# Sixteen feed-forward tiles written out on every engine in place of a loop over tiles 2 to 13

## The chip, the cores and the metric

The kernel runs on one core of a Trainium2 chip. The metric is the device time of one execution in microseconds (us). The core has five engines that run their own instruction streams and meet at semaphores: TensorE (PE in the profile; its weight loads stand as PEld), VectorE (DVE), ScalarE (ACT), GpSimd (POOL) and SyncE (SP), which issues the DMAs. Each engine has a sequencer that reads instructions, does register arithmetic, branches and waits by itself, and hands the rest to the engine; in the profile such work stands under a name with a q (DVEq, PEldq).

## The reference

Two layers work on `x` of 32 sequences of 256 tokens with 128 channels. In each layer a condition vector gives shifts, scales and gates; a normalised and modulated `x` goes through an attention with 16 heads, is gated and added, and then through a feed-forward, which is gated and added too. Layer 0's feed-forward is a set of experts. The change is in layer 1's feed-forward, which computes for each token:

```
h = silu(x W1 * s1) * (x W2 * s2)        # 128 -> 512
h = gelu(h H1 * t1)                       # 512 -> 512
h = gelu(h H2 * t2)                       # 512 -> 512
out = h W3 * s3                           # 512 -> 128
x = x + gb * out
```

The weight matrices are ternary (-1, 0, 1), with one scale per output channel.

## The kernel before

All of `x` stays on the chip in a tile `X`. The program runs one stage after the other: set-up, layer 0's attention, the experts, layer 1's attention, and layer 1's feed-forward (`ffn_1`, about the last 360 us). The last two stages exist in two variants each. A flag that the kernel computes from its data chooses one: `either` loads the flag into a register on each engine, branches to the one or the other, and jumps over the second when the first has run (lines 3080 and 3081). In the feed-forward the flag says whether the weights are exact in a short format; the variant `exact` (the argument `split` is true) runs here, and `full` (`split` is false) stands behind it and is jumped over at the very end.

The feed-forward takes tokens in 16 tiles of 512 (`NT` is 16). Values are kept transposed, channels on partitions. In the variant `exact` each value is split into a rounded part `hi` and a rest `lo`, and each product is two matmuls with the same weights, one for `hi` and one for `lo` (line 2825). A step `n` on PE does, in this order: the first 512 x 512 product of tile n (`hidden(1, n, ...)`, four blocks `m` of 4 x 2 matmuls), the two gate products of tile n + 1 (`gates`), with the last product of tile n - 1 (`last_layer`) and the transposes of tile n + 2 (`turn`, line 2683) after block 1, and the second 512 x 512 product of tile n (`hidden(2, n, ...)`), with the transposes of tile n - 1's output back to tokens (`turn_back`, line 2872) after block 1. That makes 88 matmuls of 512 columns and 8 transposes per step.

The other engines follow in orders written out by hand. ACT: the two Gelus, each computed twice, as `full` and as `hi` (lines 2914 and 2917), the tanh of the gate (2908) and `high`, the rounding of the gate's result (2902). DVE: statistics and normalisation of tile n + 2 (2648 to 2674), the gate's two multiplications (2981 and 2986), `modulate` (2692 and 2697), the scaling of the output `y_out` (2994), the residual (3000), and half of the `lo` parts of the inner layers (2785). POOL: the other `lo` parts and two small operations of the normalisation. SP stores each finished tile. Before the Gelu's result of block m may be overwritten in its PSUM bank, PE waits in `hidden` for the `hi` part of block m - 2.

The function `stepped_tiles` sets the order of the steps on every engine: steps 0 and 1 are written out, steps 2 to 13 are one hardware loop with the tile's number in a register, and steps 14 and 15 are written out. In the loop, semaphore counts such as `n * KH + (m + 1)` and the addresses of the tile's columns in `X`, `modcol` and `out_scale` (`col`, `tile`, `tiles`) are worked out from the register by the sequencer of each engine; in the steps written out they are constants in the instructions. There is no barrier between the steps.

Of the kernel before, what the change touches and what calls it, by code (L numbers as in the profile page):

```python
# [2601 lines left out]
NT = B * T // FT  # L2602
# [124 lines left out]
def ffn_1(nc, ctx, dram, sbuf, psum, split, opening):  # L2727
# [63 lines left out]
        return bank[2 + 2 * (m % 2)], bank[3 + 2 * (m % 2)]  # L2791

    def stepped_tiles(eng, step):
        step(0)
        step(1)
        with eng.Fori(2, NT - 2) as n:
            step(n)
        step(NT - 2)
        step(NT - 1)

    def sync(sp):
        def store(n):
            sp.wait_ge(x_done, n + 1)
            dst = dram["out"]
            dst = dst[:, bass.ds(n * FTT, FTT), :] if not isinstance(n, int) else dst[:, n * FTT:(n + 1) * FTT, :]
            sp.dma_start(dst, tiles(n)).then_inc(dram["out_stored"], 16)

        stepped_tiles(sp, store)

        sp.wait_ge(dram["out_stored"], 16 * NT)  # L2810

    def tensor(pe):
# [78 lines left out]
        for m in range(KH):  # L2891
            gates(0, m)
        stepped_tiles(pe, step)
        last_layer(NT - 1)
        turn_back(NT - 1)

    def scalar(act):
# [43 lines left out]
        if split:  # L2941
            high(0, KH - 1)
        stepped_tiles(act, step)

    def gpsimd(pool):
# [293 lines left out]
```

## Time and profile before

| | us |
|---|---|
| median of 3 runs (lowest, highest) | 1302.71 (1302.66, 1304.25) |
| the profiled execution | 1303.03 |
| its span, first to last instruction | 1301.1 |
| TensorE's granted clock, mean over the span | 0.972 |

| engine | busy us | share of the span | instructions |
|---|---|---|---|
| PE | 1212.8 | 93% | 13717 |
| PEld | 808.6 | 62% | 13717 |
| DVE | 1047.7 | 81% | 2935 |
| ACT | 929.9 | 71% | 1338 |
| POOL | 575.0 | 44% | 793 |

The busy time of PE counts matmuls as pipelined, so a busy PE is not PE at its peak. Register, branch and semaphore instructions are not counted as busy on any engine. In the rows further down, a stretch is given by its start and end in us from the start of the span; x96 is the number of instructions in it. In a timeline, a bracket such as [1.36 <-PE psum_all L2825] says how long the engine was idle before the instruction and what released it.

### The profile page before, as it was taken

What the parts mean: (1) busy time and instruction counts of PE and PEld (TensorE: products, weight loads), DVE (VectorE), ACT (ScalarE), POOL (GpSimd) and SP (SyncE); (2) the same over time, 40 slices, a digit from 0 to 9 for tenths busy, and PEclk for the clock granted to TensorE, in tenths of its full rate; (3) what the DMA queues carried; (4) which work ended last, traced back from release to release, by engine and by line L of the source; (5) the groups of instructions that cost most, each with busy time, mean ns of one, the idle gap of its engine ahead of it and who ended that gap; (6) DMA issues with size and microseconds to landing.
All of it is one profiled execution on the core that took longest, in us unless ns stands there. A gap on an engine that the chain in (4) does not pass through costs nothing.

```text
span 1301.1 us, 37745 instructions
## 1 busy us (share of the span) xinstructions
PE 1212.8 (93%) x13717; PEld 808.6 (62%) x13717; DVE 1047.7 (81%) x2935; ACT 929.9 (71%) x1338; POOL 575.0 (44%) x793
## 2 busy tenths in 40 slices
PE   3899999999997899996999999999789999999998
PEld 2555555555544667775555555555368787878776
DVE  5899999999967787757899999999557777777763
ACT  0699999999993565542788888888557666766765
POOL 2455555555522243323343333334146566565653
PEclk6799999999999999998999999999979999999999
DMA  4311111111002122102100000000000000000000
GB/s 142 144 34 39 38 40 36 38 37 39 26 10 58 46 57 59 44 19 78 35 14 16 17 14 16 17 15 14 8 0 10 8 16 8 16 16 8 16 8 26
DMA packets 48040, 41.68 MB, mean 32 GB/s; under 512 B 5376, under 2 KB 46688, under 8 KB 47360
## 3 DMA queue, kind: packets, MB, share of 16 engines
q1 hardware_dynamic: 47872, 39.45, 10.7%
q8 instruction: 104, 1.70, 0.5%
q14 instruction: 64, 0.52, 0.1%
HBM read 35.09 MB, written 4.34 MB: 30 GB/s over the span
## 4 chain that ended last, share of the span: by engine, by line
PE 48%; DVE 3%; issue 1%; ACT 0%; POOL 0%; ACTq 0%; DVEq 0%; POOLq 0%
PE psum_all L2825 25%; PE psum_all L2356 9%; PE psum_all L2342 4%; PE psum_all L2123 2%; PE psum_all L2382 1%; PE psum_all L2319 1%; PE psum_all L2328 1%; PE psum_all L2368 1%; PE psum_all L2309 1%; PE psum_all L2872 1%; PE psum_all L2374 1%; PE psum_all L2683 1%; PE psum_all L2115 0%; DVE ffn_gated L2981 0%; DVE ffn_xhat L2674 0%
## 5 line engine op out<-in xcount | busy, mean ns | idle before, releaser
L2443 ACT ACTIVATE a_probs<-psum_all 128x1024 f32<-128x1024 f32 x256 | 248.2, 1022 | 67.6 <-PE psum_all L2342 67.6
L2825 PE MATMUL psum_all<-ffn_hi,weights_r 128*128 128x512 f32 x704 | 284.8, 405 | 9.3 <-issue 4.1
L688 ACT ACTIVATE probs<-psum_all,biases 128x1024 f32<-128x1024 f32 x256 | 270.5, 1114 | 26.0 <-PE psum_all L594 26.0
L2825 PE MATMUL psum_all<-ffn_lo,weights_r 128*128 128x512 f32 x704 | 278.3, 395 | 0.0
L2785 POOL TENSOR_TENSOR ffn_lo<-ffn_full,ffn_hi 128x512 fp32r<-128x512 f32 x143 | 186.8, 1314 | 135.2 <-ACT ffn_hi L2902 98.7
L2825 PEld LDWEIGHTS psum_all<-ffn_hi,weights_r 128*128 128x128 f32 x704 | 134.3, 191 | 50.8 <-issue 9.9
L2825 PEld LDWEIGHTS psum_all<-ffn_lo,weights_r 128*128 128x128 f32 x704 | 134.5, 191 | 25.9
L607 PE MATMUL psum_all<-probs,vpad 128*32 128x257 f32 x2048 | 138.9, 389 | 0.3 <-ACT probs L688 0.3
L2356 PE MATMUL psum_all<-a_probs,vpad 128*32 128x256 f32 x2048 | 137.5, 386 | 0.6 <-DVE a_sums L2521 0.6
L2914 ACT ACTIVATE ffn_full<-psum_all,scales 128x512 f32<-128x512 f32 x128 | 88.4, 690 | 68.3 <-PE psum_all L2825 68.2
L2785 DVE TENSOR_TENSOR ffn_lo<-ffn_full,ffn_hi 128x512 fp32r<-128x512 f32 x64 | 55.1, 862 | 80.4 <-ACT ffn_hi L2917 80.4
L718 POOL TENSOR_TENSOR a_stack<-a_stack,a_ones 128x512 f16<-128x512 f16 x32 | 36.7, 1146 | 122.8 <-DVE a_stack L807 122.8
L2917 ACT ACTIVATE ffn_hi<-psum_all,scales 128x512 fp32r<-128x512 f32 x128 | 87.4, 683 | 0.0
L607 PEld LDWEIGHTS psum_all<-probs,vpad 128*32 128x32 f32 x2048 | 53.7, 109 | 50.3 <-issue 21.6
L2356 PEld LDWEIGHTS psum_all<-a_probs,vpad 128*32 128x32 f32 x2048 | 53.5, 109 | 50.1 <-issue 27.3
L2130 POOL TENSOR_TENSOR a_vareps<-a_moments,eps 128x2 f32<-128x2 f32 x32 | 6.3, 197 | 176.8 <-DVE a_moments L2157 176.8
L594 PE MATMUL psum_all<-a_qT,a_kT 32*128 32x256 f16 x1024 | 74.2, 275 | 9.4 <-ACT probs L688 8.1
L2902 ACT CAST ffn_hi<-ffn_full 128x512 fp32r<-128x512 f32 x64 | 39.7, 620 | 38.1 <-DVE ffn_full L2986 38.1
L2342 PE MATMUL psum_all<-a_qT,a_kT 32*128 32x256 f16 x1024 | 63.0, 274 | 1.8 <-DVE a_qT L2516 1.0
L2908 ACT ACTIVATE ffn_tanh<-psum_all,scales 128x512 f32<-128x512 f32 x64 | 43.6, 690 | 10.5 <-PE psum_all L2825 9.9
L2981 DVE SCALAR_TENSOR_TENSOR ffn_gated<-ffn_tanh,psum_all 128x512 f32<-128x512 f32 x64 | 43.6, 681 | 8.5 <-ACT ffn_tanh L2908 8.5
L2986 DVE SCALAR_TENSOR_TENSOR ffn_full<-psum_all,scales,ffn_gated 128x512 f32<-128x512 f32 x64 | 48.1, 751 | 2.3
(232 smaller groups left out, 2620.4 us busy)
## 6 DMA issues: line engine op xcount, KB each, us to landing
a_mod_gate<-modulation_table SPq DMA_DIRECT2D x64, 128.0 KB, 2.9
X<-in_x SPq DMA_DIRECT2D x32, 128.0 KB, 3.0
a_mod_norm<-modulation_table SPq DMA_DIRECT2D x32, 128.0 KB, 3.1
f<-in_f SPq DMA_DIRECT2D x2, 2048.0 KB, 10.2
e_mod_norm<-modulation_table SPq DMA_DIRECT2D x32, 128.0 KB, 3.1
out<-X SPq DMA_DIRECT2D x16, 256.0 KB, 2.3
e_gates<-modulation_table SPq DMA_DIRECT2D x32, 64.0 KB, 2.8
weights<-in_h SPq DMA_DIRECT2D x2, 1024.0 KB, 7.7
```

Source lines behind the costliest of these rows:

```text
L594: last = nc.tensor.matmul(SC[c % 2][:, (TT * r + kb) * T:(TT * r + kb + 1) * T], kT[p][rows, g, kb * P:(kb + 1) * P], qT[p][rows, g, :], s ...
L607: last = nc.tensor.matmul(PO[32 * r:32 * r + 32, :], vpad[p][:, kb, G * r + g, :], probs[:, (2 * g + r // 2) % 4, r % 2, kb, 0:UNIT], star ...
L688: nc.scalar.activation(probs[:, c % 4, :, :, 0:T].rearrange("p r k q -> p (r k) q"), SC[c % 2].rearrange("p (a q) -> p a q", q=T), ACT.Tan ...
L2342: last = nc.tensor.matmul(SC[c % 2][:, (TT * r + kb) * T:(TT * r + kb + 1) * T], kT[p][rows, g, kb * P:(kb + 1) * P], qT[p][rows, g, :], s ...
L2356: last = nc.tensor.matmul(PO[32 * r:32 * r + 32, s * T:(s + 1) * T], vpad[p][:, kb, G * r + g, :], probs[:, (2 * g + r // 2) % 4, r % 2, k ...
L2443: nc.scalar.activation(probs[:, c % 4, :, :, :].rearrange("p r k q -> p (r k q)"), SC[c % 2], ACT.Exp, scale=float(np.float32(1.0) / np.sq ...
L2785: subtract(lo[layer][:, k, :], full[layer][:, k, :], hi[layer][:, k, :].bitcast(F32), ALU.subtract).then_inc(done[layer], 1)
L2825: ins = nc.tensor.matmul(dst, weights[:, w0:w0 + P], part[layer][:, k, :], start=first and i == 0, stop=last and i == len(parts) - 1)
L2908: nc.scalar.activation(tanh[:, m % 2, :], pair(m)[0], ACT.Tanh, scale=scales[:, 0, m:m + 1]).then_inc(tanh_done, 1)
L2914: nc.scalar.activation(full[layer + 1][:, m, :], bank[m % 2], ACT.Gelu, scale=scales[:, 1 + layer, m:m + 1]).then_inc(full_done[layer + 1], 1)
L2917: nc.scalar.activation(hi[layer + 1][:, m, :], bank[m % 2], ACT.Gelu, scale=scales[:, 1 + layer, m:m + 1]).then_inc(hi_done[layer + 1], 1)
L2986: nc.vector.scalar_tensor_tensor(out=full[1][:, m, :], in0=pair(m)[1], scalar=scales[:, 1, m:m + 1], in1=gated[:, m % 2, :], op0=ALU.mult, ...
```

## The change

`stepped_tiles` calls the step once for each of the 16 tiles with a constant number, on all five engines and in both variants. What each step does, and the order of the steps and of their instructions, stay as they are.

```
     def stepped_tiles(eng, step):
-        step(0)
-        step(1)
-        with eng.Fori(2, NT - 2) as n:
+        for n in range(NT):
             step(n)
-        step(NT - 2)
-        step(NT - 1)
```

Where `n` is a constant, semaphore counts and addresses are constants too, so the register instructions of the loop body, the counter and the branch back are not emitted; the code of the twelve steps is emitted twelve times. `ffn_1` is called for `full` and for `exact`, so both grow.

## Rows read from the trace of the kernel before

**Rows 1.** The page, busy us (share of the span) and instructions of each engine.
```profile
PE 1212.8 (93%) x13717; PEld 808.6 (62%) x13717; DVE 1047.7 (81%) x2935; ACT 929.9 (71%) x1338; POOL 575.0 (44%) x793
```

**Rows 2.** Windows from one `turn` to the next: length, busy PE, PEld, DVE, ACT, POOL, clock.
```profile
988.41:1009.52 21.11, 21.11 (x97) 17.18 (x96) 15.82 (x32) 14.86 (x24) 13.02 (x11) 1.00 0.05 14
1009.52:1030.88 21.36, 21.36 (x97) 17.07 (x96) 15.92 (x33) 14.84 (x24) 12.97 (x11) 1.00 0.04 12
...
sum 256.10, PE 256.10 PEld 204.99 DVE 190.93 ACT 178.11 POOL 155.79; mean PE 21.34 PEld 17.08 DVE 15.91 ACT 14.84 POOL 12.98
```

**Rows 3.** Windows from the `turn_back` of step 1 to that of step 2.
```profile
994.50:1015.67 21.17, 21.17 (x98) 17.18 (x97) 15.62 (x32) 14.86 (x24) 13.03 (x11) 1.00 0.05 14
```

**Rows 4.** Waits of PE's weight loads, 988.41 to 1250.64: us in total, times, longest.
```profile
PEld psum_all L2825 <- DVE ffn_full L2986: 4.6, 13, 0.4
PEld psum_all L2825 <- ACT ffn_hi L2917: 3.8, 11, 0.3
```

**Rows 5.** Timeline of PE's weight loads behind `turn_back` in step 1: start, us, instruction.
```profile
996.34 0.19 PEld L2825 LDWEIGHTS psum_all<-ffn_lo,weights_r 128*128 128x128 f32 x1
...
996.80 0.19 PEld L2825 LDWEIGHTS psum_all<-ffn_lo,weights_r 128*128 128x128 f32 x1
```

**Rows 6.** Timeline of the same weight loads in step 4.
```profile
1060.21 0.19 PEld L2825 LDWEIGHTS psum_all<-ffn_lo,weights_r 128*128 128x128 f32 x1
1060.74 0.19 PEld L2825 LDWEIGHTS psum_all<-ffn_hi,weights_r 128*128 128x128 f32 x1 [0.34 <-ACT ffn_hi L2917]
1060.85 0.19 PEld L2825 LDWEIGHTS psum_all<-ffn_lo,weights_r 128*128 128x128 f32 x1
```

**Rows 7.** Timeline of ACT: second Gelu of block 1, steps 1 and 4.
```profile
995.89 0.68 ACT L2917 ACTIVATE ffn_hi<-psum_all,scales 128x512 fp32r<-128x512 f32 x1
...
1060.01 0.68 ACT L2917 ACTIVATE ffn_hi<-psum_all,scales 128x512 fp32r<-128x512 f32 x1
```

**Rows 8.** Timeline of DVE: `modulate` in steps 1 and 4.
```profile
991.12 1.00 DVE L2692 TENSOR_SCALAR ffn_full<-psum_all,modcol 128x256 f32<-128x256 f32 x2 [1.36 <-PE psum_all L2825]
...
1055.24 1.00 DVE L2692 TENSOR_SCALAR ffn_full<-psum_all,modcol 128x256 f32<-128x256 f32 x2 [1.60 <-PE psum_all L2825]
```

**Rows 9.** Register work of line 2692, 988 to 1250: ns min/median/max, first and last start.
```profile
L2692 DVEq FUSED_REGOPS  x24: 99/99/117, 1012.3 to 1247.5; - x24
L2692 DVEq ALU_OP  x12: 40/40/40, 1012.4 to 1247.4; - x12
```

**Rows 10.** Line 2796, the loop: its branch on PE's sequencer.
```profile
L2796 PEldq COMPARE_BRANCH  x12: 76/208/233, 1018.2 to 1253.2; - x12
```

**Rows 11.** Waits of SP, 1200 to 1302.
```profile
SPq L3081 <- DMA out<-X: 2.0, 1, 2.0
```

**Rows 12.** DMA queues, 1009.5 to 1250, all that there are: packets, MB, share.
```profile
q1 hardware_dynamic: 5808, 2.88, 4.1%
```

**Rows 13.** DMA queues that bring instructions, 620 to 920, in layer 1's attention.
```profile
q8 instruction: 32, 0.52, 0.8%
q14 instruction: 15, 0.12, 0.1%
```

**Rows 14.** Waits of PE's weight loads in the same attention, 620 to 925: the largest.
```profile
PEld psum_all L2356 <- issue: 26.6, 125, 0.4
```

**Rows 15.** Line 3081, branches of `either` on PE and SP: ns min/median/max.
```profile
L3081 PEldq COMPARE_BRANCH  x4: 83/1874/3767, 608.9 to 1296.8; - x4
...
L3081 SPq COMPARE_BRANCH  x4: 33/42/53, 609.1 to 1300.7; - x4
```

**Rows 16.** Timeline of DVE: its last operation of the attention.
```profile
939.00 0.42 DVE L2537 TENSOR_TENSOR X<-X,psum_all 128x256 f32<-128x256 f32 x1 [1.70 <-PE psum_all L2382]
```

**Rows 17.** Line 3080, DVE's load of the feed-forward's flag: ns, start.
```profile
L3080 DVEq TENSOR_LOAD <-exact_weights x1: 326/326/326, 941.9 to 941.9; - x1
```

**Rows 18.** The chain that ended last, its last piece: start, us, what.
```profile
1297.53 0.69 DVE X L3000
```

**Rows 19.** Line 3149, SP's drain at the program's end: ns, start.
```profile
L3149 SPq DRAIN  x1: 7/7/7, 1300.8 to 1300.8; - x1
```

## The prediction

> **What bounds the kernel now.** The share of busy time comes first: TensorE (PE) is busy for 93% of the span [rows 1], an average over stages, so the stage of the change has to be read by itself. The stretches between the transposes of two successive tiles (one `turn` to the next) say what one step of the feed-forward costs. The stretch that opens in step 1, which is written out, takes 21.11 us; the next one, which opens in step 2, the first pass of the loop, takes 21.36, and PE is busy through all of it at a granted clock of 1.00, while VectorE (DVE) has 15.9 of 21.4 us to do and ScalarE (ACT) 14.8 [rows 2]. Twelve stretches sum to 256.10 us, so the eleven that open in a loop step average (256.10 - 21.11) / 11 = 21.36. So PE sets the pace, and the question is what PE loses inside a stretch that isn't multiplying. The list of waits answers: PE's weight loads wait for DVE's `ffn_full` 13 times (4.6 us in all) and for ACT's `ffn_hi` 11 times (3.8 us) [rows 4]. The first wait is in step 1 and in every loop step, the second in loop steps only.
>
> The place of the second wait shows in the weight loads behind `turn_back`. In step 1 they keep their pace, about 0.23 us from one to the next: 996.34 to 996.80, 0.46 us for two [rows 5]. In step 4, a loop step, the same two take from 1060.21 to 1060.85, 0.64 us, and the load at 1060.74 carries the wait for `ffn_hi` [rows 6]. That is the bank wait of `hidden(2, n, 3)`. ACT ends the `ffn_hi` concerned at 995.89 + 0.68 = 996.57 in step 1 and at 1060.01 + 0.68 = 1060.69 in step 4 [rows 7]; measured from each step's `turn` (988.41 and 1052.24, the latter 2 x 21.36 after 1009.52), 8.16 and 8.45 us, so ACT is 0.29 us later in the loop. It was made late by DVE: after PE's last gate product, DVE's `modulate` starts after 1.36 us of idleness in step 1 and after 1.60 us in step 4 [rows 8], 0.24 us later for the same release. What stands there in the loop and not in step 1 is address arithmetic on the tile's number: line 2692 has 24 fused register operations of 0.099 us and 12 of 0.040 on DVE's sequencer, one pair and one single per loop step [rows 9]. They can't run ahead of the wait that stands before them. The delay goes down the chain `modulate`, `y_out`, gates 2 and 3, ACT's `high` and second Gelu, and reaches PE.
>
> **The change, part by part.** (a) *The late `modulate`.* Twelve loop steps become steps like step 1. By the two pairs of weight loads the wait gives back 0.64 - 0.46 = 0.18 us a step; by the stretches from `turn` to `turn_back` to `turn`, 15.21 against 15.02 (1015.67 to 1030.88, 994.50 to 1009.52), 0.19. (b) *The first wait.* From `turn` to `turn_back` step 1 takes 994.50 - 988.41 = 6.09 us, step 2 takes 1015.67 - 1009.52 = 6.15 [rows 2, 3]: 0.06, because the register operations ahead of the first gate go too. (c) *Sum.* (a) and (b) together are 0.25 a step, 21.36 - 21.11, and both fall in all twelve steps: 12 x 0.25 = 3.0 us. What is late next is the wait for `ffn_full`, still there in step 1, and PE's own 88 wide products; nothing more is to be had from register work.
>
> (d) *The branch back.* On PE it takes 0.208 us [rows 10]; PE's sequencer runs it while queued products go on, and the stretches show no further stall. Removing it: nothing, and its price lies inside the 0.25 if it has one. Setting up the counter, once per engine: nothing, it is under step 1's last products. (e) *Stores.* SyncE's register work and branch go; a store of a finished tile is waited for by no engine before the end, so nothing. The queues get the same DMAs in the same order, and no wait is added.
>
> (f) *More instructions to fetch.* Between 1009.5 and 1250 us the only DMA queue that moves anything is the one of the tables and outputs [rows 12]: the loop needs no instruction fetch at all. Written out, each engine must fetch its steps. What that costs is not shown for this stage, so it is bounded from the layer-1 attention, which is straight code: 47 fetches in 300 us (32 of 16 KB, 15 of 8 KB) [rows 13], while the largest of the waits of PE's weight loads there that no data explains is 0.4 us, 125 times before one form of product [rows 14], which are far more than the fetches. From below the cost is nothing (fetches run beside work); from above it is a whole stall per fetch, taken in the rivals. I take nothing, the nearer row being 47 hidden fetches; the stretch 988.41 to 1009.52 is itself straight code on all engines in its first half.
>
> The Trainium skill (Runtime: NRT & Kernel Launch, section Instruction fetch mechanics) says that a taken branch whose target lies outside the loaded window stalls on a fetch, and prefers full unrolling for that reason. By that rule a loop too long for the window would lose 12 such stalls and the change would give more than 3.0 us; the trace shows that this loop is not such a one, since its edge takes 0.2 us and nothing is fetched. The same rule speaks against the change at the jump past the other variant, which grows too.
>
> (g) *The last jump.* Each engine ends by jumping over the other variant (`full`), which the change writes out as well. Of PE's four such jumps the longest takes 3.767 us, of SyncE's four 0.053 [rows 15]; and after DVE's jump at the end of attention (its last operation begins at 939.00) the next instruction comes at 941.9, some 2.8 us later [rows 16, 17]. At the end DVE's last operation starts at 1297.53 [rows 18] and SyncE, held by the last output (2.0 us), drains at 1300.8 [rows 11, 19]. A DVE jump that loses 2.8 us would end near 1300.4, under that cover; at PE's 3.7 it would stick out by some 0.5 us. I take 0 and keep 0.5.
>
> *The time.* The profiled execution took 1303.03 us (span 1301.1 and 1.9 around it). 1303.03 - 3.0 = 1300.0; the median of the runs is 0.32 lower, so 1302.71 - 3.0 = **1299.7**.
>
> **The rivals.**
> *No change, because step 1 is no model.* Step 0 still carries the start of the stage, where PE waits for its first tile, so in step 1 ACT and DVE may simply be ahead, and steps 2 to 13 would settle at 21.36 written out too. For: only one undisturbed straight stretch exists. Against: in step 1 DVE waits for PE (1.36 us idle) before `modulate`, so any lead is used up there; the 0.24 us arises after that. Time 1302.7. Chance 0.12.
> *The last jump on SyncE misses.* If the longer `full` puts SyncE's target out of reach, 2.8 to 3.7 us come after the last output with no cover: 1299.7 + 3 = 1302.5 to 1303.4, no change in sum. Against: SyncE's jump is 0.03 to 0.05 us in all four cases, and each store is one instruction. Chance 0.06. The rule of the Trainium skill on taken branches would allow such a miss; no row shows one on SyncE.
> *Fetching stalls the straight steps: slower.* An engine reaches the end of the code that it has before the next piece is there, and PE stands for it. One stall at DVE's 2.8 us gives back nearly all of the 3.0; from the second on the kernel is slower. At the density of the 8 KB fetches in attention (15 in 300 us) twelve steps (256 us) have about 13, so up to 13 x 2.8 = 36 us: 1336. Against: the hidden fetches there. With two to four stalls it is 1305 to 1311. Chance 0.08.
>
> **How the numbers follow.** The forecast has 0.74. Its own range is 12 x 0.18 = 2.2 (the weight loads alone, less 0.5 of a last jump gives 1.7) up to 3.5 (0.29 us of ACT's lead per step, if PE could use all of it), with a few tenths for the runs: 1299.0 to 1301.0. The range reaches up to the two cases of no change, and leaves the stalls out: 1298.8 to 1302.9. A change of 0.2% is 2.6 us, about what this kernel's runs can tell from none; the forecast lies 0.4 beyond that line, so some 0.7 of its chance is faster and the rest the same: faster 0.54, same 0.38 (0.20 of the forecast and the first two rivals), slower 0.08, the third.
>
> **What would show it.** Right: stretches from `turn` to `turn` of 21.1 us in all steps to 13; no wait of PE for `ffn_hi` from steps 2 to 13 in the list; `modulate` with 1.36 us of idleness; instruction fetches of 16 KB between 1010 and 1250 us with no gap on PE beside them; no register operations on lines 2692 and 2796. Wrong: steps that stay at 21.36 with the wait for `ffn_hi` in its place (first rival); a gap of several us on one engine next to an instruction fetch (third); an end in which SyncE's or DVE's drain comes more than 3 us after the last residual (second, and (g)). If the stretches fall below 21.0 the register work cost more than the rows show.

## The result and the profile after

In the first comparison the written-out kernel takes 1299.11 us (median of 7 runs, 1296.43 to 1300.99) and the kernel before 1303.03 (median of 7, 1301.61 to 1306.88): ratio 0.9966 [0.9952, 0.9980]. Applied to the 1302.71 us shown before, that is 1298.3, 1.4 us below the forecast of 1299.7 and 0.5 below the low end of its range. A second comparison on another occasion (below) gives 0.9977 [0.9963, 0.9991], which is 1299.7. Faster is right, and the size is right within what the runs tell; the time of the first comparison lies outside the range.

The profiled execution of after took 1298.31 us, 4.7 less than that of before. By the page PE's busy time is 5.0 us less, while DVE's and ACT's stay within 1 us and POOL's within 2 [rows 1]:

```profile
PE 1207.8 (93%) x13717; PEld 808.7 (62%) x13717; DVE 1046.9 (81%) x2935; ACT 929.8 (72%) x1338; POOL 573.2 (44%) x793
```

Windows of after from one `turn` to the next, as [rows 2] of before (length, then busy PE, PEld, DVE, ACT, POOL, granted clock). The first opens in step 1, the second and the third are the two longest, in steps 4 and 9; the sum is over twelve.

```profile
986.07:1007.16 21.09, 21.09 (x98) 17.21 (x97) 15.85 (x32) 14.85 (x24) 12.82 (x11) 1.00 0.05 14
...
1049.32:1070.62 21.30, 21.20 (x97) 17.21 (x96) 16.05 (x32) 14.85 (x24) 12.84 (x11) 1.00 0.05 14
...
1155.01:1176.42 21.41, 21.39 (x98) 17.14 (x97) 15.87 (x32) 14.83 (x24) 12.81 (x11) 1.00 0.05 13
...
sum 253.65, PE 253.52 PEld 206.45 DVE 190.18 ACT 178.13 POOL 153.93; mean PE 21.13 PEld 17.20 DVE 15.85 ACT 14.84 POOL 12.83
```

Ten of the twelve are 21.08 to 21.11, 21.09 in the mean, where the forecast has 21.11. Two are longer, by 0.21 and 0.32 us, and that was not forecast. PE's waits, as [rows 4]: the one for `ffn_full` stays, the one for `ffn_hi` went from 11 times to one, in the second long step.

```profile
PEld psum_all L2821 <- DVE ffn_full L2982: 4.3, 13, 0.5
PEld psum_all L2821 <- ACT ffn_hi L2913: 0.5, 1, 0.5
```

The chain of causes in step 5, one of the former loop steps. PE's weight loads behind `turn_back`, where [rows 6] had 0.64 us for two, take 0.46 (1078.77 to 1079.23), as in step 1:

```profile
1078.77 0.19 PEld L2821 LDWEIGHTS psum_all<-ffn_lo,weights_r 128*128 128x128 f32 x1
1079.06 0.19 PEld L2821 LDWEIGHTS psum_all<-ffn_hi,weights_r 128*128 128x128 f32 x1
1079.23 0.19 PEld L2821 LDWEIGHTS psum_all<-ffn_lo,weights_r 128*128 128x128 f32 x1
```

DVE's `modulate` in the same step starts after 1.36 us of idleness, no longer 1.60 [rows 8], and ACT's `ffn_hi` ends 5.45 us after that start (1078.33 + 0.68 - 1073.56), as in both steps of before (995.89 + 0.68 - 991.12, 1060.01 + 0.68 - 1055.24) [rows 7, 8]. ACT followed DVE, as the forecast read it. DVE's and ACT's timelines:

```profile
1073.56 0.99 DVE L2692 TENSOR_SCALAR ffn_full<-psum_all,modcol 128x256 f32<-128x256 f32 x2 [1.36 <-PE psum_all L2821]
```

```profile
1078.33 0.68 ACT L2913 ACTIVATE ffn_hi<-psum_all,scales 128x512 fp32r<-128x512 f32 x1
```

Where [rows 12] had no fetch of instructions, the queues of after from 985 to 1250 us bring twenty, ten of 16 KB and ten of 8 KB (packets, MB, share):

```profile
q8 instruction: 10, 0.16, 0.2%
q14 instruction: 10, 0.08, 0.1%
```

The end of after. The branches of line 3077 (ns min/median/max), as [rows 15], are as short on SP as before; the last residual, SP's wait for the last output and its drain answer to [rows 18, 11, 19]:

```profile
L3077 SPq COMPARE_BRANCH  x4: 33/36/45, 606.2 to 1295.8; - x4
...
L3077 PEldq COMPARE_BRANCH  x4: 87/1785/3851, 606.4 to 1292.0; - x4
```

```profile
1292.73 0.69 DVE X L2996
```

```profile
SPq L3077 <- DMA out<-X: 1.9, 1, 1.9
```

```profile
L3145 SPq DRAIN  x1: 51/51/51, 1296.2 to 1296.2; - x1
```

From the last residual's start to the drain it was 1300.8 - 1297.53 = 3.27 us, and is 1296.2 - 1292.73 = 3.47. SP's branch itself is short, but from it to the drain it was 0.1 us (1300.7 to 1300.8) [rows 15, 19], and is 0.4 (1295.8 to 1296.2). DVE's last branch and drain, first in before and then in after:

```profile
L3081 DVEq COMPARE_BRANCH  x4: 47/53/59, 608.9 to 1297.5; - x4
L3149 DVEq DRAIN  x1: 183/183/183, 1298.1 to 1298.1; - x1
```

```profile
L3077 DVEq COMPARE_BRANCH  x4: 47/53/66, 606.3 to 1292.7; - x4
L3145 DVEq DRAIN  x1: 73/73/73, 1295.5 to 1295.5; - x1
```

So DVE's way past the other variant went from 0.6 to 2.8 us, and still ends before SP drains.

**Where the 4.7 us came from.** Two windows, from the `turn_back` of step 1 to that of step 14 (thirteen steps, counted from its first weight load), in before and in after:

```profile
994.27:1271.67 277.40, 277.22 (x1245) 221.67 (x1244) 203.23 (x390) 193.07 (x313) 166.08 (x140) 1.00 0.04 12
```

```profile
992.16:1266.89 274.73, 274.44 (x1246) 223.21 (x1244) 202.35 (x390) 193.11 (x313) 164.24 (x140) 1.00 0.05 13
```

The steps give 277.40 - 274.73 = 2.67 us; the rest of the stage lost 0.3 (0.1 at its start, 0.2 at its end). The other 2.2 us were there before the stage began: its first weight load comes at 942.99 us in before and at 940.79 in after, in code that the change doesn't touch.

### The profile page after: what moved, and what is told of

It is laid out like the page before. It is cut to its first block, busy times and chain, and to the rows that moved or that the text cites. A ratio compares the mean times of both kernels' runs of the same rounds, so it can differ in the third digit from the quotient of the medians.

```text
span 1296.5 us, 36994 instructions
## 1 busy us (share of the span) xinstructions
PE 1207.8 (93%) x13717; PEld 808.7 (62%) x13717; DVE 1046.9 (81%) x2935; ACT 929.8 (72%) x1338; POOL 573.2 (44%) x793
## 4 chain that ended last, share of the span: by engine, by line
PE 48%; DVE 3%; issue 1%; ACT 0%; POOL 0%; DVEq 0%; POOLq 0%
PE psum_all L2821 24%; PE psum_all L2356 9%; PE psum_all L2342 4%; PE psum_all L2123 2%; PE psum_all L2382 2%; PE psum_all L2319 1%; PE psum_all L2328 1%; PE psum_all L2368 1%; PE psum_all L2309 1%; PE psum_all L2868 1%; PE psum_all L2374 1%; PE psum_all L2115 0%; PE psum_all L2683 0%; DVE ffn_gated L2977 0%; DVE ffn_xhat L2674 0%
## 5 line engine op out<-in xcount | busy, mean ns | idle before, releaser
L594 PEld LDWEIGHTS psum_all<-a_qT,a_kT 32*128 32x128 f16 x1024 | 22.8, 92 | 43.4 <-ACT probs L688 29.3
```

Source lines behind the costliest of these rows:

```text
L594: last = nc.tensor.matmul(SC[c % 2][:, (TT * r + kb) * T:(TT * r + kb + 1) * T], kT[p][rows, g, kb * P:(kb + 1) * P], qT[p][rows, g, :], s ...
```

## The experiments

Theory A, in the expectations, is the forecast's: register arithmetic on DVE, between its wait for PE and `modulate`, makes each loop step late. The rivals are worded in each expectation: the loops of the other engines, the placing of code, the earlier stages. Ratios are against the kernel before, run beside on the same chip.

**e1, e2: both kernels again**, unchanged.

> The kernel before, unchanged, as a kernel of its own, to see the scatter. Theory A (the change gives some 2.4 to 3.0 us inside the feed-forward's steps; the rest of the measured 3.9 to 4.4 us is the scatter of earlier stages, whose clock comes back at another moment in each execution): ratio 1.000 within 0.15%, steps of the loop 21.36 us, but the time at which PE's first feed-forward product starts (942.99 us in the profile before, 940.79 in the changed kernel's) differs by 1 us or more from 942.99. Theory C (the earlier stages became faster by the change itself, through the place of code): the start stays at 943.0 within 0.3 us.

> The changed kernel once more. Theory A: ratio 0.9975 to 0.9982 (2.4 to 3.2 us), steps of 21.08 to 21.11 us in the profile but for one or two that an instruction fetch on DVE makes 0.2 to 0.35 longer, and a start of the feed-forward anywhere from 940.5 to 943.5 us. Theory C: ratio 0.9965 again and a start at 940.8.

The kernel before against itself: 0.9995 [0.9983, 1.0008], 1301.87 us. The written-out kernel: 0.9977 [0.9963, 0.9991], 1299.13 us. In e1's trace the thirteen steps take 277.47 us and the feed-forward starts at 941.14, not at 942.99; in e2's 274.90 and 941.01:

```profile
991.53:1269.00 277.47, 277.28 (x1246) 221.67 (x1244) 203.26 (x390) 192.90 (x313) 166.18 (x140) 1.00 0.04 12
```

```profile
990.94:1265.84 274.90, 274.66 (x1245) 223.25 (x1244) 202.36 (x390) 193.03 (x313) 164.21 (x140) 1.00 0.05 13
```

So the 2.2 us ahead of the stage are a scatter of the kernel before itself. It arises in more than one place. One is the start of the experts. In both executions PE is busy for at most 0.89 us of the 3 between 391 and 394 us; behind that the granted clock is 0.58 for 4 us in before, a mean between its two levels of 1.2 and 2.4 GHz that lies near the lower, and 1.00 in e1 (windows, columns as above).

```profile
391.00:394.00 3.00, 0.89 (x7) 0.69 (x7) 2.09 (x8) 0.00 (x0) 0.00 (x0) 1.00 0.00 0
394.00:398.00 4.00, 3.75 (x12) 1.60 (x10) 3.21 (x14) 0.37 (x1) 0.89 (x2) 0.58 0.41 109
```

```profile
391.00:394.00 3.00, 0.73 (x4) 0.37 (x4) 1.93 (x9) 0.37 (x1) 0.00 (x0) 1.00 0.02 7
394.00:398.00 4.00, 3.95 (x20) 2.04 (x20) 3.26 (x16) 0.23 (x1) 1.11 (x4) 1.00 0.44 117
```

The same products of line 72 took up to 0.634 us in before and at most 0.390 in e1 (line 72 on PE, 394 to 426 us: ns min/median/max).

```profile
L72 PE MATMUL psum_all<-ident x28: 379/380/634, 394.0 to 423.8; 128*128 128x512 f16 x28
```

```profile
L72 PE MATMUL psum_all<-ident x31: 272/379/390, 394.5 to 424.3; 128*128 128x512 f16 x28, 128*128 128x256 f16 x3
```

The same kernel, after nearly the same idleness, lost its clock for some us in one execution and kept it in the other. By the starts of the same operations on DVE, before falls 1.7 us behind e1 there (from 0.7 at 400 us to 2.4 at 403). e1 did not keep it: at 435 us they are level. Most of what stays arises at the end of the experts, where the distance grows from 0.7 us at 585 to 1.8 at 591. PE is busy for 0.71 us in before and 0.62 in e1 of the 2 between 584 and 586; behind that before has the lower level of the clock, and e1 the upper one:

```profile
586.00:588.00 2.00, 1.91 (x9) 1.91 (x10) 1.30 (x5) 0.00 (x0) 0.00 (x0) 0.50 0.00 0
```

```profile
586.00:588.00 2.00, 1.87 (x19) 1.47 (x21) 1.75 (x7) 0.59 (x2) 0.00 (x0) 1.00 0.00 0
```

After and e2 have 1.00 in both places, win the same 1.7 us on before in the first and 0.9 and 1.2 in the second, and keep most of it. The first part of the feed-forward scatters too: from its first weight load to the `turn_back` of step 1 it takes 51.28 and 50.39 us in before and e1, 51.37 and 49.93 in after and e2.

**e3, e4: DVE alone, and all but DVE.** In `stepped_tiles` of the running variant only DVE is written out (e3), or every engine but DVE (e4); the other variant keeps its loop on every engine.

```
+        if split and eng is nc.vector:        # e4: eng is not nc.vector
+            for n in range(NT):
+                step(n)
+        else:
             ...
```

> Steps 2 to 13 written out on DVE alone (in the variant that runs); PE, ACT, POOL and SP keep the loop. Theory A (DVE's register work ahead of modulate and of the gates is what PE waits for): steps of 21.10 us, no wait of PE for ffn_hi, ratio 0.9976 to 0.9983. Rival B (register work, counter and branch of all engines matter, PE's own among them): less than half of it, steps of 21.25 us or more.

> Steps written out on PE, ACT, POOL and SP; DVE alone keeps the loop. Theory A: steps stay at 21.34 to 21.37 us with the wait for ffn_hi, ratio 1.000 within 0.1%. Rival B: steps fall by more than 0.1 us.

e3: 0.9972 [0.9954, 0.9989], thirteen steps in 274.93 us. e4: 0.9984 [0.9970, 0.9999], thirteen steps in 277.01.

```profile
991.45:1266.38 274.93, 274.76 (x1245) 222.84 (x1244) 202.22 (x390) 193.13 (x313) 165.31 (x140) 1.00 0.04 13
```

```profile
991.44:1268.45 277.01, 276.84 (x1246) 222.51 (x1244) 203.17 (x390) 192.99 (x313) 164.96 (x140) 1.00 0.05 13
```

By the traces DVE's writing out gives 2.5 us and that of the four other engines 0.4. e4's ratio is below the expected 0.999 to 1.001, and alone would allow more; its trace still has every wait of PE of before, those for `ffn_hi` too:

```profile
PEld psum_all L2829 <- DVE ffn_full L2990: 4.6, 13, 0.4
PEld psum_all L2829 <- ACT ffn_hi L2921: 3.8, 11, 0.4
```

**e5: only the variant that doesn't run.** `full` is written out, `exact` keeps its loop.

```
+        if not split:
+            for n in range(NT):
+                step(n)
+        else:
             ...
```

> Only the variant that is jumped over (full) is written out; the variant that runs keeps its loop, so that the program grows and the place of code changes, and nothing else. Theory A: steps stay at 21.36 us with the wait for ffn_hi, ratio 1.000 within 0.13%; the stretch from the last turn_back but one to the end grows by 0.5 us at most (a last jump that must fetch, under the cover of the last store). Theory C (place of code): ratio below 0.9985.

1.0002 [0.9985, 1.0018], and thirteen steps in 277.51 us: more code to jump over costs nothing that can be told.

**e6, e8: the arithmetic moved, the loop kept.** In the loop, DVE copies the tile's two pairs of columns into a small tile ahead of its wait for PE, so the register work is done early. e8 also puts DVE's `low(2, n, 3)` behind the first two gates.

```
+    cols, cols_done = sb("cols", [P, 2, FB]), sem("cols")
...
+            nc.vector.tensor_copy(cols[:, :, :], modcol[:, 2:4, bass.ds(n * FB, FB)]).then_inc(cols_done, 1)
+            dve.wait_ge(cols_done, n - 3)
         dve.wait_ge(turned, n + 1)
```

> The loop stays on all engines. In the loop DVE copies the two columns of modcol that modulate needs to a fixed small tile before it waits for PE, so that the address work of line 2692 lies in DVE's idle time and not behind the wait; all else is as before. Theory A: the wait for ffn_hi goes, modulate starts after some 1.40 us of idleness with the copy counted out, steps of 21.15 to 21.20 us (the 0.05 of the first wait stay), none of them lengthened by an instruction fetch, ratio 0.9980 to 0.9987. Rival B: steps stay at 21.3 us or more.

> The loop stays; DVE copies the columns early (as in the kernel before this one but one) and computes the low part of block 3 after the first two gates. Theory A: steps of 20.85 to 20.95 us without one that is longer, as no instruction is fetched in the loop, ratio 0.9945 to 0.9960, as fast as the written-out kernel with the same move or faster. Rival: what writing out saves beside modulate (0.05 us a step and PE's branch) makes the loop slower than that kernel by over 0.1 us a step.

Both missed. e6: 1.0024 [1.0007, 1.0042], though PE's waits for `ffn_hi` are gone. e8: 1.0091 [1.0074, 1.0109]; here `low(2, n, 3)` has taken the idle time ahead of `modulate`, the copy takes 1.253 us in place of 0.758 in e6 (why, no run shows), and the wait for `ffn_hi` is back, larger than before:

```profile
PEld psum_all L2831 <- ACT ffn_hi L2923: 11.7, 11, 1.1
```

In e6 something else had slowed PE: even from step 14 to step 15, written out in both kernels, the same 78 operations took 17.23 us (16.81 in before) at a granted clock of 1.00. The new tile of 16 bytes had pushed all tiles behind it 32 bytes on. e9 and e10 take the two apart.

**e9, e10: the copy without the shift, the shift without the copy.** e9 is e6 with the small tile allocated last; e10 is the kernel before with an unused tile in the place of e6's.

```
+    pad = sb("pad", [P, 4])          # e10, ahead of full0, hi0, lo0
```

> The kernel before with its loop on every engine, and one edit: in the loop, VectorE copies the tile's two columns (8 bytes each of two rows) into a small tile ahead of its wait for the turned tile, so that the address arithmetic stands ahead of that wait; the small tile is allocated last, so that no other tile's address changes (in e6_loop_columns_early it moved all tiles behind it by 32 bytes). Theory A (the loop cost its time by address arithmetic between the wait and the first modulate): the wait for ffn_hi goes, steps of 21.12 to 21.20 us in place of 21.36, -1.9 to -2.9 us in all, ratio 0.9978 to 0.9986; TensorE's pace per product stays 0.227 us. Rival (what the copying of columns costs, not the tiles' addresses, slowed e6): pace 0.2325 us and steps of 21.46 again, ratio 1.002.

> The kernel before and one unused tile of 16 bytes per partition, allocated ahead of the feed-forward's full0, hi0 and lo0, so that the tiles of the feed-forward stage lie 32 bytes further on. Theory (the tiles' addresses set TensorE's pace in this stage): 0.2325 us per product in place of 0.2267, straight steps 1 and 15 longer as in e6 (17.23 us in place of 16.81 between the turnings back of steps 14 and 15), loop steps 21.36 + up to 0.5 = 21.7 to 21.9, +5 to +7 us, ratio 1.004 to 1.0055. Rival (addresses are nothing, e6 was slowed by the copying): steps of 21.36, ratio 1.000.

e9: 0.9986 [0.9968, 1.0004]; the ratio alone doesn't tell it from 1, the trace does. Thirteen steps take 275.11 us, and the wait for `ffn_hi` is gone from the list of PE's waits:

```profile
993.77:1268.88 275.11, 274.93 (x1246) 222.29 (x1244) 210.99 (x402) 192.81 (x313) 166.22 (x140) 1.00 0.04 13
```

```profile
PEld psum_all L2832 <- DVE ffn_full L2993: 4.5, 13, 0.4
PEld psum_all L2832 <- issue: 0.6, 3, 0.2
```

That is 2.3 of the 2.67 us with the loop kept on every engine, so it was the arithmetic behind DVE's wait, not the loop as such. e10: 1.0017 [0.9998, 1.0036], below the expected 1.004 to 1.0055 and by the runs alone not told from 1; by its trace thirteen steps take 279.99 us, and the stretch from the `turn_back` of step 14 to that of step 15 takes 17.24:

```profile
992.34:1272.33 279.99, 279.79 (x1246) 221.73 (x1244) 204.16 (x390) 193.47 (x313) 167.69 (x140) 1.00 0.04 12
1272.33:1289.57 17.24, 17.24 (x78) 13.90 (x77) 4.18 (x7) 10.99 (x18) 7.78 (x7) 1.00 0.05 16
```

The shift alone slows PE, as expected; its price in a loop step, 21.55 against 21.36 us, is less than the 0.3 to 0.5 expected, because PE's waits shrink as its products lengthen (those for `ffn_full` from 4.6 to 2.9 us in all, those for `ffn_hi` from 3.8 to 2.8).

**e11, e13, e14: DVE's code moved.** Memsets on DVE ahead of its feed-forward work, 32 of them in e11 and e13, 64 in e14, so that its later code lies further on. In e11 their tile stands ahead of `full1`, in e13 and e14 it is allocated last.

```
+        if split:
+            for i in range(32):               # e14: 64
+                nc.vector.memset(shift[:, i:i + 1], 0.0)
```

> The changed kernel, with 32 memsets of one column each into a tile of their own on VectorE ahead of its feed-forward work, so that all its later code lies some KB further on (about 3 us more once, in a time when TensorE waits for the first gate). Theory (the two long steps, the 3rd and the 9th, are VectorE's instruction fetches that fall into a critical stretch of the step): the long steps move to other places or vanish, most steps stay 21.07 to 21.12. Rival (they belong to the data or to another engine): the 3rd and the 9th stay long, at 21.3 and 21.4. Time: 1299 to 1303 us, the memsets' 2 to 3 us once.

> The changed kernel with 32 memsets of one column each on VectorE ahead of its feed-forward work, as in e11_straight_shifted_code, but into a tile that is allocated last, so that no other tile moves: TensorE's pace stays 0.227 us per product. Theory (the two long steps, the 3rd and the 9th, come from VectorE's instruction fetches, which it makes at fixed places of its code, some 2.7 steps apart): the fetches come about a quarter of that distance, some 14 us, earlier against the step; the pair of long steps changes, to other steps or to none, all others 21.07 to 21.13. Rival (data, or another engine's code): the 3rd and the 9th stay at 21.3 and 21.4 us. One look only, 1297 to 1303 us.

> As e13_shifted_by_32 with 64 memsets: the fetches come some 28 us, more than a step, earlier. Theory: again another pattern of long steps than the 3rd and 9th, and another than in e13; each long step has a stretch of VectorE in which one instruction starts 0.15 to 0.35 us late beside a transfer of its instruction queue. Rival: the 3rd and the 9th stay long. One look only, 1297 to 1304 us.

e11 told nothing of the long steps: its tile moved the tiles behind it by 128 bytes, and that too slowed PE (17.23 us from step 14 to 15, all steps before 21.38 to 21.41). Of its 1308.02 us some 4 were lost ahead of the stage, which began at 945.89; its window 580 to 600 us has a granted clock of 0.74, e13's 1.00. e13 and e14, one run each, took 1299.25 and 1299.22 us. Their thirteen steps, in e13 and then in e14:

```profile
993.23:1267.64 274.41, 274.24 (x1246) 223.24 (x1245) 202.22 (x390) 193.21 (x313) 164.31 (x140) 1.00 0.05 13
```

```profile
993.28:1267.62 274.34, 274.17 (x1246) 223.23 (x1244) 202.21 (x390) 193.26 (x313) 164.43 (x140) 1.00 0.05 13
```

No long step is left in either (21.06 to 21.19 throughout), and the gain in the steps is 277.40 - 274.4 = 3.0 us. Counted from `turn_back` to `turn_back`, the 3rd and the 9th of the thirteen steps were long in after (21.31 and 21.43) and e2 (21.29 and 21.40); in e3, where in this variant nothing but DVE was written out, the 9th was (21.46) and the 3rd hardly (21.20). So the place of DVE's code makes the long steps. e14's other expectation, a pattern of long steps of its own, was not met. In after, DVE's `modulate` in the second long step starts 0.35 us late (1.71 us of idleness in place of 1.36); ahead of the first one a small operation of the statistics starts 0.20 us late with nothing to wait for, and through POOL's `ffn_rstd` the normalisation that feeds on it 0.19. DVE's timeline:

```profile
1042.89 0.32 DVE L2656 BATCH_NORM_AGGREGATE ffn_moments<-ffn_stats 128x2 f32<-128x6 f32 x3 [0.20 <-issue]
...
1044.68 1.31 DVE L2674 TENSOR_SCALAR ffn_xhat<-X,ffn_moments,ffn_rstd 128x128 f32<-128x128 f32 x1 [0.19 <-POOL ffn_rstd L2667]
...
1158.30 0.99 DVE L2692 TENSOR_SCALAR ffn_full<-psum_all,modcol 128x256 f32<-128x256 f32 x2 [1.71 <-PE psum_all L2821]
```

Some 0.7 us after each, DVE's queue fetches 8 KB; the one from 1158.5 to 1159.5:

```profile
q14 instruction: 1, 0.01, 2.6%
```

In e3, where the other engines keep the loop, this queue's transfers are DVE's from step 2 on: 8 KB at 1042.94, 1098.03, 1158.38 and 1213.76 us. An operation of DVE starts late 0.7 us ahead of the first and of the third, and none does ahead of the second and the fourth:

```profile
1042.26 0.32 DVE L2656 BATCH_NORM_AGGREGATE ffn_moments<-ffn_stats 128x2 f32<-128x6 f32 x3 [0.20 <-issue]
...
1157.71 1.00 DVE L2692 TENSOR_SCALAR ffn_full<-psum_all,modcol 128x256 f32<-128x256 f32 x2 [1.72 <-PE psum_all L2829]
```

Against the step, DVE's transfers come 13 to 16 us earlier in e13 than in e3 and 27 to 31 earlier in e14, about the 14 and 28 expected. So the late operations go with the places where DVE passes from one fetched piece of code to the next; what its sequencer does there no row shows.

**e7, e12: a better order in the written-out kernel.** e7 puts DVE's `low(2, n, 3)` behind the first two gates. e12 also puts ACT's first tanh between the two activations of the last block.

```
             if gated_next:
                 gate(n + 1, 0)
                 gate(n + 1, 1)
+            low(2, n, 3)                       # DVE, from between norm_b and the gates
...
-                gelu(1, n, m)                  # ACT, e12
+                gelu(1, n, m, (lambda: gate(n + 1, 0)) if gated_next and m == KH - 1 else None)
```

> The changed kernel, with one more edit: on DVE the low part of block 3 of layer 2 comes after the first two gates and not before them. Theory A (what is late next in each step is PE's wait for ffn_full, 0.25 to 0.30 us, and DVE makes it late with that low part, 0.68 us): the wait for ffn_full leaves steps 0 to 13, steps of 20.80 to 20.90 us, ratio to the kernel before 0.9945 to 0.9958. A rival: the second wait (ffn_hi) or the low part itself takes its place, and steps stay above 21.0 us.

> The written-out kernel with two changes of order: VectorE's subtraction low(2, n, 3) behind its first two gates (as in e7_straight_low_moved), and on ScalarE the first gate's tanh between the two activations of the last block of layer 1 in place of behind both. Theory (what was left of the wait for ffn_full is now set by ScalarE's tanh, 0.26 us late): the wait for ffn_full in the gates goes from 0.26 to under 0.1 us a step, steps of 20.8 to 20.9 us, ratio 0.9935 to 0.9950. Rival (TensorE's own products have to come first, the tanh waits for them in either order): steps stay 21.03, ratio 0.9958.

e7: 0.9958 [0.9940, 0.9977], steps of 21.03 us where less was expected. The wait for `ffn_full` only shrank, from 4.3 to 3.4 us, since DVE's gate now waits for ACT (DVE's waits):

```profile
DVE ffn_gated L2977 <- ACT ffn_tanh L2904: 5.8, 13, 0.5
```

e12: 0.9955 [0.9930, 0.9980], 1296.88 us, the fastest of all. The wait for `ffn_full` is gone from PE's list, which has one entry left, in the one long step, and thirteen steps take 272.30 us:

```profile
PEld psum_all L2821 <- ACT ffn_hi L2915: 0.5, 1, 0.5
```

```profile
990.54:1262.84 272.30, 272.23 (x1245) 224.12 (x1244) 210.88 (x390) 193.25 (x313) 168.38 (x140) 1.00 0.05 13
```

Steps of 20.92 to 20.95 us miss the expected 20.8 to 20.9 narrowly. Against after that is 274.73 - 272.30 = 2.4 us by the traces; the runs alone, with both intervals, don't separate e12 from e7.

## Why the prediction was right, and where it was not

**(a), (b), (c): right.** Written-out steps are like step 1, 21.07 to 21.13 us in after and e2 but for the two long ones, and where no fetch lengthens a step by more than 0.1 us (e13, e14) thirteen steps give the 3.0 us of the sum. The cause is shown from three sides: DVE written out alone gives it (e3), the others without DVE do not (e4), and the loop with the arithmetic moved ahead of the wait gives most of it (e9). The forecast split it as 0.19 and 0.06 a step and put both to register work, the first on DVE; e9, which moves that first part alone, gives 2.29 us, and 12 x 0.19 is 2.28. What the other engines' loops cost is 0.4 us in all (e4).

**(f): mis-sized.** Instruction fetches were taken at nothing. Two of DVE's in after fell where PE depends on DVE, and two steps are 0.21 and 0.32 us longer than the mean of the others, 21.09; 3.0 became 2.67 (2.6 against e1 in e2). The nearer bound, 47 hidden fetches in attention, was right for nearly all twenty. The Trainium skill (Runtime: NRT & Kernel Launch, section Instruction fetch mechanics) says that the cost of passing from one fetched block to the next in straight code is mostly hidden; the trace agrees, with these two exceptions.

**(d), (e): right.** PE's branch back and the stores leave no mark of their own: e4, which writes out PE and SyncE too, has 0.4 us for all that is not DVE's.

**(g): right on DVE, mis-sized on SyncE.** From DVE's last operation in attention to its next instruction it is 2.9 us by their starts and 2.5 from the operation's end, not 2.8. The last jump on DVE did come to lose that much, 2.8 us in after for 0.6 in before, and stays under the last store as the forecast had it. SyncE's took nothing in the sum, and from its branch to its drain it went from 0.17 to 0.46 us; so it is in all seven traces of kernels written out on every engine in both variants, and 0.16 or 0.17 in the other nine. From the `turn_back` of step 14 to the end the six of the seven with their tiles in place take 29.61 to 30.06 us, while before, e1, e3, e4, e5 and e9 take 29.26 to 29.56. So the end is some 0.3 us longer, within the 0.5 that was kept for it.

**The step that failed** is the bound on the time: "a few tenths for the runs", under a term that was right. Two executions of one kernel differ by 1.9 us in the stages before, as the starts at 942.99 and 941.14 show, the 29 runs of the kernel before beside e9 lie between 1298.45 and 1313.43 us, and a ratio of seven runs to seven carries an interval of 0.0028, 3.6 us. Between the forecast's ratio of 0.9977 and the 0.9966 of the first comparison nothing need have happened in the kernel: e2 measured 0.9977 with the same code, and the kernel before 0.9995 against itself (e1). A low end of 1298.8 left 0.9 us for that; the half-width of the interval is 1.8. That e2 meets the forecast to the digit is luck by the same measure: the traces give 2.6 or 2.67 us in the steps, less some 0.3 at the end, where the forecast has 3.0.

**The rivals.** No change, because step 1 is no model: out, by ten steps of 21.1. A miss of the last jump on SP: out at its 2.8 to 3.7 us; 0.3 is what the end shows. Fetches that stall the straight steps: operations of DVE start late beside two of its fetches, by 0.2 to 0.35 us, not by 2.8 us at each.

## What to carry to other kernels

Read a loop against a copy of its own step that is written out: the difference per pass, times the passes, was the gain to 0.1 us where nothing else interfered. What cost here in the loop was register arithmetic that stood behind a wait on a critical chain, so one engine written out, or the arithmetic moved ahead of the wait, brought nearly all of it. Take the range from the scatter of whole executions, stages that the change doesn't touch included, and after adding a tile look at the pace of unchanged work before judging an edit.

## What the runs showed of the hardware

The addresses of tiles set TensorE's pace at a granted clock of 1.00: 32 bytes further on for all feed-forward tiles (e6, e10), or 128 for those from `full1` on (e11), the stretch from the `turn_back` of step 14 to that of step 15, the same in all these kernels, grew from 16.81 to 17.23 or 17.24 us, 2.5%. Which tile's address it is was not tried.

A copy of four columns, 128 x 4, takes 0.75 us on DVE in e9, and 1.253 in e8, where it stands right behind a subtraction; why is not shown (ns min/median/max, in e8):

```profile
L2690 DVE COPY ffn_cols<-modcol x12: 1253/1253/1255, 1012.3 to 1258.3; 128x4 f32 x12
```

Beside two of DVE's fetches of 8 KB an operation on the critical chain started 0.2 to 0.35 us late (after, e2, e3), and 32 instructions more ahead of them were enough to move both places off it (e13). DVE's jump past the variant that doesn't run, from branch to drain, takes 0.6 us in before and 2.8 in after; it took 3.0 as well where only `full` was written out (e5), and where only the code ahead of the jump was (e3).
